# Projecting two units at once, and dividing attention results on VectorE before TensorE gathers them

## The diff under test

The query and result projections are made for two units at a time: one matmul per weight chunk with 224 moving columns for each of the first two tiles of 128 channels, and for the last 64 channels one matmul of 64 weight columns per unit, the two units in the two halves of the array. In units 0 to 23 VectorE no longer copies a burst and divides after a transpose. It spreads each head's sum over its 32 rows by a shuffle, takes the reciprocal of the whole burst, multiplies, and adds the two segments; the transposes ahead of the division go, and TensorE gathers the 16 rows of each head by a matmul with a 0/1 matrix. The scheduler gets the new steps and estimates (excerpts; a burst of 448 columns is given 0.62 us for the reciprocal).

```diff
-            def queries(u):
...
-                for t, (c0, _) in enumerate(COLS):
-                    for k in range(NT):
-                        last = mm(MI[:, t * SQ:(t + 1) * SQ], WQ[l][:, k, c0:c0 + 128], XT[:, k, b, :],
-                                  start=(k == 0), stop=(k == NT - 1))
-                last.then_inc(q_ready, 1)
+            def project(pair, part, w, x):
+
+                c0 = COLS[part][0]
+                for k in range(NT):
+                    last = mm(MI[:, 0:WIDE], w[:, k, c0:c0 + 128], x(k, None), start=(k == 0), stop=(k == NT - 1))
+                if part:
+                    return last
+                for k in range(NT):
+                    for e in range(2):
+                        last = mm(MI[64 * e:64 * e + 64, WIDE:WIDE + SQ], w[:, k, 256:C], x(k, e),
+                                  start=(k == 0), stop=(k == NT - 1), tile_position=(0, 64 * e))
+                return last
...
             def final_heads(u):
...
-                for s in range(len(SEGS[l])):
-                    for g in range(GROUPS):
-                        dst = ST[1][0:SQ, s * 128:s * 128 + 128] if g == 4 else \
-                            [ST[0], OT][s][0:SQ, g * 128:g * 128 + 128]
-                        last = nc.tensor.transpose(dst, OTS[:, g, s, :], IDN[:, :])
-                last.then_inc(o2_ready, 1)
...
+                    for t in range(NT):
+                        for e in range(2 if t < 2 else 1):
+                            dst = MI[64 * e:64 * e + 64, t * SQ:(t + 1) * SQ]
+                            last = mm(dst, SEL[:, :], OTS[:, 2 * t + e, 0, :],
+                                      start=True, stop=(small_groups(u) == 0), tile_position=(0, 64 * e))
...
+            def spread_sums(u, g):
+
+                heads, sums, _ = burst_parts(u, g)
+                dve.wait_ge(pv_done, u * len(BURSTS) + burst_of(g) + 1)
+                dve.wait_ge(ot_used, o_uses(u) + burst_of(g))
+                v.stream_shuffle(sums, heads, [ONE_COL] * 32).then_inc(sums_ready, 1)
+
+            def turn_sums(u, g):
+                _, sums, _ = burst_parts(u, g)
+                dve.wait_ge(sums_ready, o_uses(u) + burst_of(g) + 1)
+                v.reciprocal(sums, sums).then_inc(sums_turned, 1)
+
+            def divide(u, g):
+                heads, sums, dst = burst_parts(u, g)
+                if g == BURSTS[0][-1] and u:
+
+                    dve.wait_ge(otf_ready, u)
+                dve.wait_ge(sums_turned, o_uses(u) + burst_of(g) + 1)
+                v.tensor_tensor(dst, heads, sums, ALU.mult).then_inc(ot_used, 1)
+
+            def add_segments(u, g):
+                _, _, dst = burst_parts(u, g)
+                dve.wait_ge(ot_used, o_uses(u) + burst_of(g) + 1)
+                v.tensor_tensor(dst[:, :, 0, :], dst[:, :, 0, :], dst[:, :, 1, :], ALU.add).then_inc(segments_ready, 1)
...
+                wide = len(burst) * len(SEGS[l]) * SQ / 960
+                spread = follow("DVE", "o1", u, g, 0.2 + wide, [pv, before], "o")
+                turned = follow("DVE", "o2", u, g, 0.15 + wide, [spread], "o")
+                last = follow("DVE", "o", u, g, 0.15 + wide, [turned, past("PE", "T", u - 1)], "o")
+                if len(SEGS[l]) == 2:
+                    last = follow("DVE", "o4", u, g, 0.15 + wide / 2, [last], "o")
```

More of the change, by code:

```diff
@@ L42 @@
 QORDER = sorted(QPARTS)
+PAIRS = 4 * B // 2
+WIDE = 2 * SQ
 PROWS = 16 * len(KPARTS)
@@ L338, in unit_front @@
                 plan.leaves[copied] = first
[L339 to L347, removed]
+        pair = u // 2
+        for part in range(2 if u % 2 == 0 else 0):
+            q = pe("Q", pair, part, [2.0, 1.14][part], [past("DVE", "R", pair - B // 2, part), past("DVE", "R", pair - B // 2, 1),
+                                                        past("SP", "WQ", l), past("SP", "q", u - 1, len(QPARTS) - 1)])
+            plan.takes[q] = "misc"
+            if u == 0:
+                plan.begin[q] = LANDED["q"]
+            one = follow("ACT", "q1", pair, part, [0.5, 0.41][part], [q, past("SP", "q", u - 1, len(QPARTS) - 1)])
+            rest = follow("DVE", "q1", pair, part, [0.55, 0.42][part], [one, past("DVE", "q2", pair - 1, part)])
+            plan.leaves[rest] = q
+            two = follow("ACT", "q2", pair, part, [0.52, 0.42][part], [rest])
+            follow("DVE", "q2", pair, part, [0.55, 0.42][part], [two])
         free = past("PE", "b", u - 3, CHUNKS - 1)
         for r, part in enumerate(QORDER):
-            packed = follow("SP", "q", u, r, 0.9, [(one, two, three)[part], free], moves=0.5)
+            made = [("ACT", "q1", pair, 1), ("ACT", "q2", pair, 1), ("DVE", "q2", pair, 1)][part]
+            packed = follow("SP", "q", u, r, 0.9, [made, free], moves=0.5)
         for h in range(H):
@@ L443, in unit_back @@
             added = [copied, ready]
-        turned = pe("T", u, 0, 0.68 * (1 + small_groups(u)), [final] + added)
+        turned = pe("T", u, 0, 1.36 if l == 3 else 0.78 + 0.57 * small_groups(u), [final] + added)
         plan.takes[turned] = "misc"
-        copied = follow("ACT", "T", u, 0, 0.48, [turned])
+        copied = follow("ACT", "T", u, 0, 0.65, [turned, past("PE", "R", pair - 1, 1)])
         plan.leaves[copied] = turned
[L448 to L453, removed]
+        for part in range(2 if u % 2 else 0):
+            out = pe("R", pair, part, [2.0, 1.14][part], [copied, past("SP", "WO", l)])
+            plan.takes[out] = "misc"
+            result = follow("DVE", "R", pair, part, [0.85, 0.36][part], [out])
+            plan.leaves[result] = out
+            if l == 3:
+                follow("ACT", "S", pair, part, [1.3, 0.45][part], [result])
     def setup(i):
@@ L516 @@
 BANK, BEFORE = banks()
[L517 removed]
+MISC_USES = [(kind, u, n) for _, kind, u, n in TENSOR if kind in ("Q", "M", "t", "T", "R", "X", "N")]
 MISC_BEFORE = {use: MISC_USES[i - 1] if i else None for i, use in enumerate(MISC_USES)}
@@ L599, in build @@
         SPM = sb("spatial", [SQ, 1])
-        ONES = sb("ones", [128, 128])
+        ONES = sb("ones", [128, SQ])
         NSEL = sb("norm_select", [128, VW])
@@ L633, in build @@
         k_packed = [sem("k_packed01"), sem("k_packed2")]
-        q_packed = [sem("q_packed01"), sem("q_packed2")]
+        q_packed = [[sem(f"q_packed01_{e}"), sem(f"q_packed2_{e}")] for e in range(2)]
         s_ready, s_used = sem("s_ready"), sem("s_used")
@@ L893, in queries @@
+            def queries(pair, part):
+                u = 2 * pair
                 l, b = layer(u), batch(u)
                 if b == 0:
-                    pe.wait_ge(wq_in[l], 32)
+                    pe.wait_ge(wq_in[l], 48)
                 if u == 0:
-                    pe.wait_ge(pads_zeroed, 1)
+                    pe.wait_ge(pads_zeroed, 2)
                 if l == 0:
-                    pe.wait_ge(x_first if b == 0 else x_rest, 32 if b == 0 else 32 * (B - 1))
+                    pe.wait_ge(x_first if b == 0 else x_rest, 64 if b == 0 else 32 * (B - 2))
@@ L909, in scores, with x @@
+                def x(k, e):
+                    if e is None:
+                        return XT[:, k, b:b + 2, :].rearrange("p e q -> p (e q)")
+                    return XT[:, k, b + e, :]
+                project(pair, part, WQ[l], x).then_inc(q_ready, 1)
             def scores(u, h):
                 if h == 0:
-                    pe.wait_ge(q_packed[0], 96 * (u + 1))
+                    pe.wait_ge(q_packed[u % 2][0], 96 * (u // 2 + 1))
                     pe.wait_ge(k_packed[0], 96 * (u + 1))
@@ L1032, in final_transpose @@
                     pe.wait_ge(vb_ready, small_nth(u))
[L1033 to L1039, removed]
+                misc_free(("T", u, 0))
@@ new lines, in final_transpose @@
+                if l < 3:
+                    if u == 0:
+                        pe.wait_ge(sel_ready, 1)
+                    for t in range(NT):
[3 more added lines that the diff above has]
+                                      start=True, stop=(small_groups(u) == 0), tile_position=(0, 64 * e))
+                        for k in range(small_groups(u)):
+                            for e in range(2 if t < 2 else 1):
+                                c0 = 128 * t + 64 * e
+                                last = mm(MI[64 * e:64 * e + 64, t * SQ:(t + 1) * SQ], VB[:, k, c0:c0 + 64],
+                                          PST[u % 2][:, k, :], start=False, stop=(k == small_groups(u) - 1),
+                                          tile_position=(0, 64 * e))
+                else:
+                    for t in range(NT):
+                        r = min(128, C - 128 * t)
+                        dst = MI[0:r, t * SQ:(t + 1) * SQ]
+                        mm(dst, OS[:, 128 * t:128 * t + r], IDN[0:SQ, 0:SQ], start=True, stop=False)
+                        last = mm(dst, VB[:, 0, 128 * t:128 * t + r], PST[u % 2][:, 0, :], start=False, stop=True)
@@ L1040, in final_transpose, with final_project, x @@
```

(107 more changed lines are left out.)

213 lines of the change are left out of this document (113 added, 100 removed).

## The computation

```python
q = heads(x @ w_q)
out = attend(q, heads(text @ w_k), heads(text @ w_v))            # softmax over the text tokens
out = out + attend(q, heads(ip @ w_k_ip), heads(ip @ w_v_ip))    # a softmax of its own over the image tokens
x = x + merge(out) @ w_out + b_out
```

## Baseline

| | before |
|---|---|
| median of 3 runs | 1373.45 us |
| the profiled execution | 1374.76 us |
| its span | 1372.9 us |
| TensorE busy | 1303.2 us (95%), 12323 matmul records |
| VectorE busy | 745.9 us (54%) |
| ScalarE busy | 454.3 us (33%) |
| GpSimd busy | 222.7 us (16%) |
| chain that ended last: TensorE's share | 88% |
| query projections, line 905 | 72.1 us of TensorE, 576 records |
| result projections, line 1049 | 72.0 us of TensorE, 576 records |

### Profiler output for the unedited kernel

One profiled execution on the slowest core, in us unless ns is written; L12 is line 12 of the kernel. 1 busy time (PEld: TensorE's weight loads), 2 busy tenths in 40 slices (PEclk: granted clock), 3 DMA queues, 4 the chain that ended last, 5 costly groups with the idle time before them and its releaser, 6 DMA issues.

```text
span 1372.9 us, 31268 instructions
## 1 busy us (share of the span) xinstructions
PE 1303.2 (95%) x12323; PEld 946.8 (69%) x12323; DVE 745.9 (54%) x2553; ACT 454.3 (33%) x991; POOL 222.7 (16%) x387
## 2 busy tenths in 40 slices
PE   7499999999999999999999999999999999999985
PEld 5267888877777777778787777766666666565553
DVE  1165666665666666555555555556455555556533
ACT  1023433343444444443333333321221313132121
POOL 1111111101111111110000000022222222222321
PEclk9799999999999999999999999999999999998997
DMA  9975555585556667755555555441431414040000
GB/s 281 163 147 86 75 88 83 86 174 84 86 103 95 98 97 98 137 83 95 81 79 80 80 85 90 69 73 31 56 57 30 71 38 64 1 63 1 9 6 5
DMA packets 145702, 110.73 MB, mean 81 GB/s; under 512 B 87360, under 2 KB 145556, under 8 KB 145556
## 3 DMA queue, kind: packets, MB, share of 16 engines
q1 hardware_dynamic: 116740, 77.18, 39.8%
q10 hardware_dynamic: 28816, 31.55, 8.2%
HBM read 46.71 MB, written 1.35 MB: 35 GB/s over the span
## 4 chain that ended last, share of the span: by engine, by line
PE 88%; SPq 4%; DVE 2%; issue 2%; ACT 1%; POOL 1%; DMA 1%; ACTq 1%; POOLq 0%; DVEq 0%
PE kv L881 15%; PE kv L1000 14%; PE kv L865 9%; PE scores L919 8%; PE o_acc L984 7%; PE scores_t L951 7%; PE misc L905 4%; PE misc L1049 4%; PE kv L857 3%; PE kv L887 3%; PE kv L875 2%; PE misc L1038 2%; PE kv L871 2%; PE misc L1035 2%; PE o_acc L981 2%; PE scores_t L1025 2%
## 5 line engine op out<-in xcount | busy, mean ns | idle before, releaser
L1382 DVE TENSOR_REDUCE neg_max<-scores 112x1 f32<-112x77 f32 (+2 forms) x960 | 356.6, 405 | 56.5 <-PE scores L919 56.1
L1177 ACT ACTIVATE probs<-scores_t 128x448 f32<-128x448 f32 (+3 forms) x480 | 244.6, 542 | 383.0 <-PE scores_t L951 382.0
L1000 PE MATMUL kv<-probs,gram 128*128 128x448 f32 (+1 forms) x480 | 201.7, 556 | 0.2 <-DVE k_rest L1336 0.2
L919 PE MATMUL scores<-k_packed,q_packed 96*112 96x375 bf16 x640 | 193.9, 332 | 6.3 <-DMA q_packed<-q_parts 4.8
L951 PEld LDWEIGHTS scores_t<-q_packed,k_packed 100*128 100x128 bf16 (+3 forms) x1920 | 147.7, 112 | 62.4 <-issue 15.3
L951 PE MATMUL scores_t<-q_packed,k_packed 100*128 100x112 bf16 (+3 forms) x1920 | 169.8, 216 | 11.3 <-ACT probs L1177 4.9
L1380 DVE COPY small_scores<-scores 112x8 f32<-112x8 f32 (+1 forms) x480 | 76.0, 158 | 145.7 <-PE scores L919 144.3
L1608 POOL TENSOR_TENSOR k_parts<-k_rest,k_parts 128x367 bf16<-128x367 f32 (+3 forms) x96 | 71.1, 740 | 456.7 <-ACT k_parts L1088 439.2
L1000 PEld LDWEIGHTS kv<-probs,gram 128*128 128x128 f32 (+1 forms) x480 | 85.2, 187 | 77.7 <-issue 72.5
L1645 POOL TENSOR_TENSOR gp<-gp 128x448 f32<-128x448 f32 x80 | 90.4, 1130 | 255.6 <-DVE gp L1454 255.6
L1454 DVE TENSOR_TENSOR gp<-kv,probs 128x448 f32<-128x448 f32 (+1 forms) x120 | 74.9, 625 | 104.2 <-PE kv L1000 104.2
(11 more groups left out here) (132 smaller groups left out, 1527.1 us busy)
## 6 DMA issues: line engine op xcount, KB each, us to landing
k_packed<-k_parts SPq DMA_DIRECT2D x192, 187.5 KB, 6.9
ctx<-in_ctx ACTq DMA_DIRECT2D x32, 750.0 KB, 4.8
q_packed<-q_parts SPq DMA_DIRECT2D x192, 56.0 KB, 6.4
k_packed<-k_parts SPq DMA_DIRECT2D x192, 23.5 KB, 3.3
k_packed<-k_parts SPq DMA_DIRECT2D x192, 23.4 KB, 3.3
small_v_rep<-small_v ACTq DMA_DIRECT2D x40, 100.0 KB
q_packed<-q_parts SPq DMA_DIRECT2D x192, 14.0 KB, 5.9
wb_k<-in_S_k SPq DMA_DIRECT2D x3, 640.0 KB, 7.8
```

The lines of the kernel that those rows point to most:

```text
L919: mm(SB_[n % 2][0:SQ, 0:T], QP[u % 3][0:PROWS, h, :], KP[u % 3][0:PROWS, h, :], start=True, stop=True).then_inc(s_ready, 1)
L1000: m = mm(dst[0:r, 0:4 * SQ], GM[u % 3][j][0:rj, 128 * (i - j):128 * (i - j) + r], PT[gn % 3][0:rj, j, :], start=(j == 0), stop=(j == i))
L1177: nc.scalar.activation(PT[gn % 3][0:r, c, :], ST[n % 2][0:r, 0:4 * SQ], ACT.Exp, scale=SCALE).then_inc(exp_done, 1)
L1382: last = v.tensor_reduce(MX[:, s * H + h:s * H + h + 1], src[0:SQ, t0:t1], AX.X, ALU.max, negate=True)
```

## Measured

The edit cost 6.7% of the run time.

The changed kernel takes 1465.35 us (median of 4 runs, 1461.28 to 1473.28) against 1373.18 us (4 runs): 1.0672 times as long, 95% interval 1.0647 to 1.0697, 92 us slower. The forecast was 1352 us.

The account below looks back on a forecast made before the run. TensorE was taken to bound units 0 to 23 (busy 250 of 255 us). 1373 less 52 saved plus 35 of stalls gives about 1356, set at 1352 us for possibly faster wide reciprocals; 8 in 10 between 1322 and 1392.

Parts of the forecast that it names:

- 52 us saved on TensorE: Units 0 to 23 and layer 3: paired projections about 31 us, dropped transposes 25 counted, layer 3 a little less; together about 52 us.
- 35 us of stalls: VectorE empties the two-deep score banks: about 1.1 us of TensorE stall for each of 32 bursts of 448 columns, 35 us.
- 2.9 us for 448 columns: Reciprocal on VectorE: 20 columns take 278 ns, 40 take 403, so 6.2 ns per column; the plan counts 0.6 us.
- hide: Bursts of 224 columns were taken to bring no TensorE stall, unlike those of 448 at about 1.1 us each.
- 7 forecast: Two-segment layers: VectorE gains about 7 us of work a unit, up to near 90% busy.
- the paired projections' saving: Query and result projections: a pair of units goes from 4.5 to 3.5 us, over 16 pairs and both projections about 31 us.
- 230 forecast: Paired projections: a wide record of 224 columns takes about 230 ns, read from 325 ns for 320 columns.
- 25 counted: Units 0 to 23: 200 transposes at about 160 ns go, some 30 us with their latency, of which 25 us were counted.
- The forecast's way to slower: Each long reciprocal holds up key remainders and the next values burst, costing its 2.3 us excess 32 times: about 1400 us; slower 0.25.

## Review

### Why the prediction was wrong

**The main cause: the reciprocals.** The forecast was 1352 us: 52 us saved on TensorE, less 35 us of stalls that VectorE's longer chain would bring. With each burst's reciprocal replaced by a copy (which leaves out the division), and nothing else altered, the kernel took 1396.64 us instead of 1465.35: 69 of the 92 us. VectorE works in order; during a reciprocal of 2.95 us it takes no maxima, so the two score banks stay full, and the one bank of results is not freed. TensorE's waits for a score bank went from 1.4 to 31.0 us, those for the results' bank from none to 13.0; the copy brought them back to 2.7 and 0.6.

**The duration was right, its price half.** The forecast read 2.9 us for 448 columns from reciprocals of 20 and 40 columns; 2948 ns was measured, and (2948 - 1551) / 224 = 6.24 ns for a column, against 1.12 for the shuffle. The step that failed is the term of 35 us of stall: it allowed 1.1 us for each burst of 448 columns and let bursts of 224 "hide". In the changed order they don't: taking the reciprocals out gave 21 us in layer 1, where no burst is wider than 224, beside 19 and 25 us in layers 0 and 2. In an order that leaves more room for the packed maxima (below), the same exchange was worth 47, 6 and 25 us. So what one burst costs depends on the order, and the sum was 69 or 87 us, not 35. VectorE's extra work was sized fairly, 6.1 us a unit in layer 0 for 7 forecast ((213.99 - 165.42) / 8), and VectorE was busy for 63% of that layer (78% of the layer's old length), not 90, so it was not full. That the stalls come of the length of one block is read from the timelines, where the steps of one burst keep the next maxima back for 4.7 us. No run cut a long reciprocal into short ones at the same load, so length is not shown apart from load.

The term also left out that the granted clock falls when TensorE waits: in layer 0 it was 0.98 before the change and 0.91 after, in layer 1 1.00 and 0.95. The Trainium skill, page "TensorE: Matmul & The Clock Gate", section "HAM oscillation — how this bites in real kernels", tells of a clock that falls in waits for transfers and has to be regained each time; the trace agrees, with 0.74 in an idle stretch of 7 us and 0.76 in the 6.7 us of work behind it. In layer 0 the loss does not belong to the reciprocals alone: it read 0.90 with copies in their place, 0.98 with copies and more room for the maxima, and 0.90 with that room and the reciprocals.

**A term was missing: the hand-over of a unit.** The sum had no line for the wait that the old division used to cover. Ahead of a unit's transposed scores its maxima are packed by a small transfer. Before the change those scores also had to wait until the previous unit's results were transposed and divided, and the order put other work ahead of them: in layer 0 they began 5 to 8 us after the first issue of the transfer, with one wait of 3.0 us. Without that gate the scheduler, which counts some 2 us for the landing, brings the transposed scores up early: in layer 0 the transfer took 8 to 10 us from issue to use, among key and query packs, and TensorE waited 31.8 us in six such places. With the copy in place of the reciprocal, giving the landing 6 us more in the scheduler's estimates in layers 0 to 2 took 38 us off (1396.64 to 1358.33 us); with the reciprocals kept it took 20 off (1465.35 to 1444.96). Giving it in layer 0 alone, with copies, took 46 us from layer 0 and put 51 on layer 1. So the hand-over is shown to cost time, and its price is one of order. That the lost gate is what brought the scores forward is read from the two orders and not shown by a run, and the pairing has a share: alone, with the old gate, it had 11.9 us of such waits, against 3.0 before and 35.2 with the whole change.

**The savings on TensorE were sized well, and did not reach the time.** The forecast put the paired projections' saving at 31 us; their groups fell by 26.9. Wide records took 236 ns (45.3/192) for 230 forecast, narrow ones 69 (13.3/192) for 65; 31.8 us of transposes went (38.1 to 6.3), for 25 counted. With copies and room for the maxima TensorE's busy time was 49 us less than before (1303.2 to 1253.8), close to the 52 of the forecast, and the time fell by 15. The pairing alone, with the old division, took 1375.13 us, no change: of 20 us less busy time the start lost 8 (TensorE waits 10.2 us for packed keys in front of the first scores, where it waited 4.8 us for packed queries before; why was not tried), layer 0 lost 9 (with 10.0 us of waits for packed maxima) and layer 1 2. The step that failed is to count TensorE's saved time as time of the kernel, because it is 98% busy (250 of 255 us): the other half of the sum is whether the new order keeps it fed.

**The forecast's way to slower was half right, and too cheap.** It named key remainders and the next values burst, held up by each long reciprocal, and 1400 us. The wait of the values burst for its bank is there, 13.7 us after the change and 0.6 with copies. The waits for key remainders rose from 2.8 to 10.6 us, but they are not the reciprocals': with copies they were 11.2. The largest wait that went with the reciprocals is the score banks' 31.0 us; the hand-over and the clock came on top.

**What was tried and did not mend it.** Telling the scheduler the reciprocals' true length made the kernel slower, 1510.87 us, with 46.0 us of waits for packed maxima. With more room for the maxima in layers 0 to 2 and the reciprocals kept it took 1444.96 us, 87 us above the same order with copies. So the reciprocals cost 69 to 87 us, depending on the order. What remains open: with copies and that room the kernel took 1358.33 us, 15 us faster than before and not the 52 that were counted; waits of 18.7 us for exponentials (4.9 before) and the later start are part of it, and their causes were not isolated. The new division without the pairing was not built, so how the two share the 23 us that are left with copies is open as well.

### What to carry to other kernels

An engine that is half idle is not free. VectorE, at 54% before the change, cost 69 us here when it was given longer steps, because TensorE then waited for the banks that it empties. So price a step also by how long it blocks the ring of banks behind it, and not by its share of the span alone; that shorter blocks at the same load would do better was not tried here. Read an operation's time per column from two small sizes in the trace before widening it; dividing where the results are made turned reciprocals of 4 and 16 columns into ones of up to 448. And when a wait is removed, look for what it covered: a transfer that used to land behind it may become the next wait, and such waits can cost clock as well (0.90 against 0.98 in layer 0, with copies in both).

### What the runs showed of the hardware

The fp32 reciprocal on VectorE takes 6.24 ns a column on top of some 153 ns at each of these sizes (278 ns at 20 columns, 403 at 40, 852 at 112, 1551 at 224, 2948 at 448), where shuffle, multiply and copies from PSUM take about 1.1 a column (657, 624 and 624 ns at 448, 405, 389 and 389 at 224). The Trainium skill, page "VectorE: DVE Perf Modes", section "First, the fixed hardware budget", says that a reciprocal is made by an iterated divide in the hardware; the steady slope agrees with that.

Two matmul streams in the two halves of the array overlap almost fully here: 69 ns a record at 112 columns and 64 weight columns each (13.3/192), against 125 for the same columns with 128 weight columns. The small transfer of the maxima, 8.8 KB, had landed within 2.5 us of its issue in layer 2 of the changed kernel, and took 8 to 10 us from issue to use where TensorE waited for it in layer 0; in one such stretch the mean busy share of the DMA engines read 1.24.
